# Eight tables instead of ten looked up on TensorE in the first block, with split tables passing through PSUM and one transpose moved

**Trace summary.** How to read it: one execution, slowest core, us unless ns; L and a number is a source line. 1 busy time by engine, 2 the same in 40 slices (tenths; PEclk the granted TensorE clock), 3 DMA queues, 4 the chain that set the end, 5 groups by cost and what they waited for, 6 DMA issues and landing times.

```text
span 372.7 us, 14278 instructions
## 1 busy us (share of the span) xinstructions
PE 335.1 (90%) x6320; PEld 318.3 (85%) x6320; DVE 267.4 (72%) x508; ACT 103.7 (28%) x211; POOL 250.0 (67%) x263
## 2 busy tenths in 40 slices
PE   0465869799999999999999999999999999999996
PEld 0455859699889998899889998899889998899985
DVE  3999939669585995679575995679575995673221
ACT  2334314022241233122241233122341233122331
POOL 5878877777777777777777777777777677750000
PEclk9999876899999999999999999999999999999999
DMA  6966652424413333323413343323423242310000
GB/s 211 297 205 198 206 180 65 109 55 108 116 54 84 86 106 92 85 60 102 120 54 87 80 107 90 85 65 97 120 56 86 73 112 85 86 42 0 7 0 2
DMA packets 20141, 36.10 MB, mean 97 GB/s; under 512 B 6077, under 2 KB 9021, under 8 KB 20124
## 3 DMA queue, kind: packets, MB, share of 16 engines
q1 hardware_dynamic: 11932, 19.12, 18.3%
q0 software_dynamic: 8192, 16.79, 16.1%
HBM read 35.88 MB, written 0.01 MB: 96 GB/s over the span
## 4 chain that ended last, share of the span: by engine, by line
PE 82%; DVE 11%; issue 3%; ACT 2%; DMA 1%; SPq 0%; DVEq 0%
PE lk L318 18%; PE lk L320 18%; PE gm L342 14%; PE mx L365 12%; PE mx L375 8%; PE tp L330 7%; DVE onehot L517 7%; PE mx L360 3%; DVE table_lo L503 3%; DMA idb<-in_id_columns_dram 1%; ACT eT L435 1%; PE mx L352 1%; ACT featsT L442 1%; DVE gram_i L522 0%; ACT eT L424 0%
## 5 line engine op out<-in xcount | busy, mean ns | idle before, releaser
L296 POOL DMA_INDIRECT rows<-in_tbl_dram,ids_sb x256 | 249.2, 974 | 81.2 <-issue 73.8
L517 DVE TENSOR_SCALAR onehot<-idb,row_of 128x513 fp32r<-128x513 int32 x320 | 211.3, 744 | 21.9 <-PE lk L320 17.4
L318 PE MATMUL lk<-onehot,table_hi 128*128 128x256 f32 x640 | 160.2, 290 | 23.7 <-DVE table_lo L503 23.7
L320 PE MATMUL lk<-onehot,table_lo 128*128 128x256 f32 x640 | 156.0, 284 | 0.0
L318 PEld LDWEIGHTS lk<-onehot,table_hi 128*128 128x128 f32 x640 | 123.0, 192 | 24.7 <-issue 24.5
L320 PEld LDWEIGHTS lk<-onehot,table_lo 128*128 128x128 f32 x640 | 122.8, 192 | 0.2
L424 ACT ACTIVATE eT<-lk 128x512 f32<-128x512 f32 x40 | 26.6, 665 | 154.2 <-PE lk L320 154.2
L522 DVE STREAM_TRANSPOSE gram_i<-gm 128x864 f32<-128x864 f32 x16 | 17.3, 1083 | 69.1 <-PE gm L342 69.1
L342 PE MATMUL gm<-eT 128*27 128x27 f32 x4096 | 53.1, 195 | 10.0 <-issue 4.1
L342 PEld LDWEIGHTS gm<-eT 128*27 128x27 f32 x4096 | 44.5, 105 | 18.8 <-issue 14.9
L365 PE MATMUL mx<-featsT,weights 117*128 117x128 f32 x384 | 54.8, 279 | 1.0 <-ACT featsT L442 0.2
(11 more groups left out here) (24 smaller groups left out, 76.6 us busy)
## 6 DMA issues: line engine op xcount, KB each, us to landing
idb<-in_id_columns_dram SPq DMA_DIRECT2D x40, 258.0 KB
weights<-in_tbl_dram SPq DMA_DIRECT2D x10, 512.0 KB, 5.6
rows<-in_tbl_dram,ids_sb POOLq DMA_INDIRECT x256
dT<-in_r_dense_features_dram SPq DMA_DIRECT2D x16, 64.0 KB
weights<-in_W_top_dram SPq DMA_DIRECT2D x1, 702.0 KB
weights<-in_W_top_dram SPq DMA_DIRECT2D x1, 512.0 KB, 3.8
h1T<-in_W_top_dram SPq DMA_DIRECT2D x1, 256.0 KB, 8.9
weights<-in_W_top_dram SPq DMA_DIRECT2D x1, 256.0 KB, 3.1
```

The lines of the kernel that those rows point to most:

```text
L296: pool.indirect_dma_start(rows[t % T][:, x - NM, :], None, tables[f], bass.IndirectOffsetOnAxis(ids_sb[:, t, f:f + 1], 0)).then_inc(rows_i ...
L318: pe.matmul(lk[q % 2][:, h, :], table_hi[:, j, c, :], onehot[q % HOT][:, c, BS * h:BS * h + BS], start=(c == 0), stop=False)
L320: last_mm = pe.matmul(lk[q % 2][:, h, :], table_lo[:, j, c, :], onehot[q % HOT][:, c, BS * h:BS * h + BS], start=False, stop=(c == VC - 1))
L517: dve.tensor_scalar(onehot[q % HOT][:, c, 0:IDP * IDW], idb[n % 2][:, :, 0:IDW], row_of[:, c:c + 1], None, ALU.is_equal).then_inc(onehot_o ...
```

**Timings so far.**

| what | value |
|---|---|
| time, median of 3 runs | 372.99 us (370.8 to 373.57) |
| the profiled execution's own time / its span | 374.52 / 372.7 us |
| TensorE matmuls busy (PE) | 335.1 us, 90% |
| VectorE busy (DVE) | 267.4 us, 72% |
| GpSimd busy (POOL) | 250.0 us, 67% |
| ScalarE busy (ACT) | 103.7 us, 28% |
| one table's high part on ScalarE (L416), mean | 1059 ns |
| one copy of four transposed tables on ScalarE (L435), mean | 624 ns |
| TensorE idle before a lookup (L318), released by the subtraction L503 | 23.7 us |

**Reference program.**

```python
e = jnp.stack([tbl_0[ids[:, 0]], ..., tbl_25[ids[:, 25]]], axis=1)      # (2048, 26, 128)
sd = jnp.einsum('bfd,bd->bf', e, dense)
ss = jnp.einsum('bfd,bgd->bfg', e, e)
z = jnp.concatenate([dense, sd, ss[:, iu, ju]], axis=1)                 # iu, ju: upper triangle
h = jnp.concatenate([z, dense], axis=1)                                 # 607 columns
h = jnp.maximum(h @ W_top1 + b_top1, 0.0)                               # 607 x 512
h = jnp.maximum(h @ W_top2 + b_top2, 0.0)                               # 512 x 256
y = h @ W_top3                                                          # 256 x 1
```

**Patch.** Block 0 looks up eight of the ten small tables on TensorE (`NM0 = 8`). The two others (tables 17 and 18 of the reference, places 8 and 9) are gathered for its two tiles by GpSimd, into memory of `gram_i` and `feats[1]`, and transposed by `turn_extra`. They are still split in block 0, behind the first tile's product, since the later blocks look them up. In TensorE's loop this is chosen by branches on the loop's register. For the first eight tables ScalarE writes the high part twice, once to PSUM (in banks of `gm` and `mx`) and once to SBUF, and VectorE subtracts the one in PSUM. In every block the transpose `turn(s, 1, 3)` goes from in front of `layer1` to between its two halves, with ScalarE's copies ordered to match.

```diff
+    NM0 = 8
+    PAIRS, PAIRS0 = NM // 2, NM0 // 2
...
+        mx_banks = pb("mx", [P, 2, 4, P])
+        mx = [mx_banks[:, j, :, :] for j in range(2)]
+        hi_for_low = [gm[:, :, :].rearrange("p i f -> p (i f)"), mx_banks[:, :, :, :].rearrange("p j m b -> p (j m b)")]
...
+        extra = [gram_i[:, :, :].rearrange("p g f -> p (g f)"), feats[1][:, :]]
...  GpSimd, ahead of the 16 gathers of tiles 0 and 1
+                    for j, f in enumerate(LOOKED[NM0:]):
+                        pool.indirect_dma_start(
+                            extra[t][:, D * j:D * j + D], None, tables[f],
+                            bass.IndirectOffsetOnAxis(ids_sb[:, t, f:f + 1], 0)
+                        ).then_inc(extra_in[t], 16)
...  TensorE
+            def turn_extra(i):
+                pe.wait_ge(looked_copied, 4)
+                pe.wait_ge(extra_in[i], 16 * (NM - NM0))
+                for j in range(NM - NM0):
+                    last_mm = pe.transpose(lk[0][:, i, P * j:P * j + P], extra[i][:, D * j:D * j + D], ident[:, :])
+                last_mm.then_inc(extra_turned, 1)
...
+            def layer1(t, i, half):
+                if half == 0:
+                    pe.wait_ge(h2_taken, t + 1)
+                for m in (2 * half, 2 * half + 1):
...
             def any_block(s):
-                for q in range(PAIRS):
+                for q in range(PAIRS0):
                     look_up_pair(s, q)
...
                 with pe.If(s > 0):
-                    layer1(T * s - 1, 1)
+                    look_up_pair(s, PAIRS0)
+                with pe.If(s < 1):
+                    turn_extra(0)
+                turn(s, 0, FILLS - 1)
+                with pe.If(s > 0):
+                    layer1(T * s - 1, 1, 0)
+                    layer1(T * s - 1, 1, 1)
                 gram(s, 0)
+                with pe.If(s < 1):
+                    turn_extra(1)
                 turn(s, 1, 0)
                 turn(s, 1, 1)
                 with pe.If(s > 0):
                     layer2(T * s - 1)
                 turn(s, 1, 2)
                 turn_feats(T * s, 0)
-                turn(s, 1, 3)
                 pe.wait_ge(w1s_ok, 1)
                 pe.wait_ge(w1_in, 16)
-                layer1(T * s, 0)
+                layer1(T * s, 0, 0)
+                turn(s, 1, 3)
+                layer1(T * s, 0, 1)
                 gram(s, 1)
...  ScalarE
             def table_high(j):
                 act.wait_ge(raw_in[RAW_AT[j]], 16 * RAW_COUNT[j])
+                if j < NM0:
+                    if j >= 2:
+                        act.wait_ge(lo_ok, j - 1)
+                    act.activation(hi_for_low[j % 2].bitcast(fp32r), raw_table(j), ACT.Copy).then_inc(hi_for_low_ok, 1)
                 act.activation(table_hi[:, j, :, :].rearrange("p c d -> p (c d)"), raw_table(j),
                                ACT.Copy).then_inc(hi_ok, 1)
...  block 0
+            extra_out(0)
+            items_out(0, FILLS - 1)
             dense_out(0)
+            table_high(8)
+            table_high(9)
+            extra_out(1)
             items_out(1, 0)
             items_out(1, 1)
             feats_out(0)
             items_out(1, 2)
             act.wait_ge(b1_in, 16)
+            h1_out(0, "h1a", (0, 1))
             items_out(1, 3)
             dense_out(1)
-            h1_out(0, "h1a", (0, 1))
             h1_out(0, "h1b", (2, 3))
...  VectorE
             def table_low(j):
-                dve.wait_ge(hi_ok, j + 1)
-                dve.tensor_tensor(table_lo[:, j, :, :].rearrange("p c d -> p (c d)"), raw_table(j),
-                                  table_hi[:, j, :, :].rearrange("p c d -> p (c d)").bitcast(fp32),
+                if j < NM0:
+                    dve.wait_ge(hi_for_low_ok, j + 1)
+                    high = hi_for_low[j % 2]
+                else:
+                    dve.wait_ge(hi_ok, j + 1)
+                    high = table_hi[:, j, :, :].rearrange("p c d -> p (c d)").bitcast(fp32)
+                dve.tensor_tensor(table_lo[:, j, :, :].rearrange("p c d -> p (c d)"), raw_table(j), high,
                                   ALU.subtract).then_inc(lo_ok, 1)
...
-            for q in range(PAIRS):
+            for q in range(PAIRS0):
                 compare_ids(0, q)
                 table_low(2 * q)
                 table_low(2 * q + 1)
+            dve.wait_ge(lo_ok, NM0 - 1)
+            dve.memset(gm[:, :, :].rearrange("p i f -> p (i f)"), 0.0).then_inc(gram_turned, 1)
+            table_low(8)
+            table_low(9)
             dve.wait_ge(w1s_in, 16)
             dve.wait_ge(w1d_in, 16)
             dve.tensor_tensor(w1s, w1s, w1d, ALU.add).then_inc(w1s_ok, 1)
```

More of the change, by code:

```diff
@@ L71, in dlrm_tower_kernel @@
     NM = len(LOOKED)
-    PAIRS = NM // 2
+    NM0 = 8
+    PAIRS, PAIRS0 = NM // 2, NM0 // 2
     RAW = 3
@@ L79, in dlrm_tower_kernel @@
     order = slot_order(F)
-    assert PAIRS == 5 and ITEMS == 27
+    assert PAIRS == 5 and PAIRS0 == 4 and ITEMS == 27
     Z = F * (F + 1) // 2
@@ L95, in dlrm_tower_kernel, with pairs_before @@
     MADE = (2, 0, 1, 3, 4)
-    pair_order = [(0, q) for q in range(PAIRS)] + [(s, q) for s in range(1, S) for q in MADE]
+    pair_order = [(0, q) for q in range(PAIRS0)] + [(s, q) for s in range(1, S) for q in MADE]
     pair_at = {what: i for i, what in enumerate(pair_order)}
+    def pairs_before(s):
+        return PAIRS0 + PAIRS * (s - 1) if s > 0 else 0
     def made_with(s, q):
@@ L143, in dlrm_tower_kernel @@
         gm = pb("gm", [P, GT, SLOT])
-        mx = [pb(f"mx{j}", [P, 4, P]) for j in range(2)]
+        mx_banks = pb("mx", [P, 2, 4, P])
+        mx = [mx_banks[:, j, :, :] for j in range(2)]
+        hi_for_low = [gm[:, :, :].rearrange("p i f -> p (i f)"), mx_banks[:, :, :, :].rearrange("p j m b -> p (j m b)")]
         ids_first_in = sem("ids_first_in")
@@ L165, in dlrm_tower_kernel @@
         hi_ok = sem("hi_ok")
+        hi_for_low_ok = sem("hi_for_low_ok")
         lo_ok = sem("lo_ok")
@@ L169, in dlrm_tower_kernel @@
         looked_copied = sem("looked_copied")
+        extra_in = [sem(f"extra_in{i}") for i in range(T)]
+        extra_turned = sem("extra_turned")
+        extra_copied = sem("extra_copied")
         turned = sem("turned")
@@ L179, in dlrm_tower_kernel @@
         y_ok = sem("y_ok")
[L182 to L185, removed]
+        W2 = 2 * VC * D
+        assert (ZC + 1) * N1 <= W2 and M1 * N2 <= VC * D
+        w1 = weights[0:ZK, 0:ZC * N1].rearrange("p (k n) -> p k n", k=ZC)
+        w1s = weights[:, ZC * N1:(ZC + 1) * N1]
         w2 = weights[:, W2:W2 + M1 * N2].rearrange("p (k n) -> p k n", k=M1)
         w1d = h1T[:, :, :].rearrange("p m b -> p (m b)")
+        extra = [gram_i[:, :, :].rearrange("p g f -> p (g f)"), feats[1][:, :]]
         def raw_table(j):
-            return weights[:, VC * D * RAW_AT[j]:VC * D * RAW_AT[j] + VC * D]
+            at = VC * D * RAW_AT[j]
+            return weights[:, at:at + VC * D]
         def raw_slot_free(eng, j):
@@ L246, in _ @@
                     load_ids(0, 3)
-                if j == 7:
-                    load_ids(0, 4)
             raw_slot_free(sp, 7)
@@ L331, in turn @@
                 last_mm.then_inc(turned, 1)
+            def turn_extra(i):
[4 more added lines that the diff above has]
+                last_mm.then_inc(extra_turned, 1)
             def gram(s, i):
+                pe.wait_ge(extra_copied, i + 1)
                 pe.wait_ge(looked_copied, PAIRS * s + PAIRS + 1)
@@ L353, in turn_feats @@
                 last_mm.then_inc(mx_filled, 1)
-            def layer1(t, i):
-                pe.wait_ge(h2_taken, t + 1)
-                for m in range(M1):
+            def layer1(t, i, half):
+                if half == 0:
+                    pe.wait_ge(h2_taken, t + 1)
+                for m in (2 * half, 2 * half + 1):
                     out = mx[1 - m // 2]
@@ L408, in _ @@
             turn_feats(N - 1, 1)
-            layer1(N - 1, 1)
+            layer1(N - 1, 1, 0)
+            layer1(N - 1, 1, 1)
             layer2(N - 1)
@@ L419, in looked_out, with extra_out @@
             def looked_out(s, q):
-                act.wait_ge(looked_up, PAIRS * s + q + 1)
+                act.wait_ge(looked_up, pairs_before(s) + q + 1)
                 if q == 0 and s > 0:
                     act.wait_ge(gram_done, T * s)
-                act.activation(eT[:, :, 2 * q:2 * q + 2],
-                               lk[q % 2][:, :, :].rearrange("p f n -> p n f"), ACT.Copy).then_inc(looked_copied, 1)
+                act.activation(eT[:, :, 2 * q:2 * q + 2], lk[q % 2][:, :, :].rearrange("p f n -> p n f"),
+                               ACT.Copy).then_inc(looked_copied, 2 if (s, q) == (0, PAIRS0 - 1) else 1)
+            def extra_out(i):
+                act.wait_ge(extra_turned, i + 1)
+                act.activation(eT[:, P * i:P * i + P, NM0:NM],
+                               lk[0][:, i, :].rearrange("p (f n) -> p n f", n=P), ACT.Copy).then_inc(extra_copied, 1)
             def dense_out(t):
```

(20 more changed lines are left out.)

**Estimate beforehand.** VectorE was taken to set the pace in block 0, and TensorE to run almost without a gap afterwards. 373.0 - 4.2 (block 0) + 2.8 (moved turn, all blocks) = 371.6 us, range 367.5 to 375.5.

**Effect.** Run time went up by 1.5%.

The kernel after takes 377.42 us (median of 4 runs, 376.67 to 379.5), the kernel before 372.42 us in the same comparison: ratio 1.0147, 95% interval 1.0098 to 1.0195. The change makes the kernel slower, by 5.0 us between the medians and 5.5 us by the ratio. The profiled execution has a span of 377.2 us against 372.7.

A forecast was written before the change was run, and what follows sets the result against it.

The forecast's parts named there:

- 4.2 us gained in block 0: Block 0: with two tables fewer looked up, the features' transpose starts at 54.7 us instead of 58.89; 4.2 us gained, not 7.5.
- 2.8 us lost in all blocks: All eight blocks: the moved turn no longer covers ScalarE's copy of the features; up to 3.5 us, counted as 2.8.
- this cost and its size, 0.44 us a block: Layer 1 in every block: its wait for ScalarE's copy grows by up to 0.44 us, 3.5 us in all.
- the small matmuls of the product may run closer after a pause: Products in all blocks: reason given for counting 2.8 us for the moved turn where the wait was up to 3.5.
- a discount of the wait from 3.5 to 2.8 us: All eight blocks: layer 1's added wait of up to 3.5 us, entered in the sum as 2.8.
- the way to the other side: TensorE's loop: skipped branches also interrupt its instruction supply, about 0.5 us a block, ending at 376 us; slower by over 1% 0.12.
- a wait of VectorE for ScalarE's late splitting: Block 0: ScalarE reaches the last two tables near 43.4 us; VectorE idles until then and subtracts until about 46.9.
- The splitting by way of PSUM: Block 0: ScalarE's splitting doubles to 2.1 us a table, held by its idle time; subtraction time stays the same.

**Why the prediction was wrong.**

The forecast was 371.6 us, slightly faster: 4.2 us gained in block 0, 2.8 us lost in all blocks. The kernel takes 377.42 us against 372.42, 1.5% slower, above the range. In the two traces block 0 gained 1.5 us and the stretch behind it lost 6.0.

**Main cause: the transpose of four gathered tables was moved away from where it covered ScalarE's copy of the features.** TensorE's order in each block was features' transpose, that turn (0.44 us), layer 1. Layer 1 needs the features that ScalarE copies out, and the turn filled that time. With this move alone made to the kernel before, it took 379.1 us, ratio 1.0173, as much as the whole loss. With the move undone in the kernel after, the ratio to the kernel before fell from 1.0147 to 1.0046. With another turn put into the gap and this one still between the halves of layer 1, the loss was gone (1.0012). The prediction named this cost and its size, 0.44 us a block (measured 0.43, 3.0 us in seven blocks).

**First step that failed: the later blocks were put at 2.8 us, "as the small matmuls of the product may run closer after a pause".** The measured 6.0 us are more than twice that: 3.0 of waiting, 2.0 in the second product of each block, and 1.1 in the first product with the pause of the branch behind it. The 256 small matmuls that make a tile's dot products did not run closer: the second such product of a block took 3.95 us instead of 3.62. In the block that was looked at, TensorE was interrupted in it twice in every 1.25 us, the spacing of GpSimd's gathers; with plain transfers in their place it took 2.3 us and the kernel 360.04 us. How much it loses depends on where it starts between two gathers: in 42 second products 3.50 to 3.73 us when it began up to 0.40 us behind a gather's start, 3.95 to 4.04 when 0.50 to 0.84. The moved turn shifted it from the one position to the other, so that the move alone lengthened a block by 0.73 us where the prediction had 0.35. The prediction had no row for a discount of the wait from 3.5 to 2.8 us. Which position the product would come to was chance, as far as the order of instructions tells.

**Second step that failed: the branch was left out of the sum.** The prediction had it only as the way to the other side, 0.5 us a block and 376 us. Passing by `turn_extra(1)` in blocks 1 to 7 left TensorE without work for 0.23 us (0.31 on its weight loads). Taking out that one branch shortened a block by 0.21 us, and by 0.50 us once the turn was back in its old place, the rest again in the products. The Trainium skill, "Runtime: NRT & Kernel Launch", section "Instruction fetch mechanics", says that a branch taken to a target outside the window of fetched instructions stalls the engine; the trace shows a stall behind a skip, without showing whether this is why. The skip behind the lookups showed none, so here one branch of the two cost time and the other did not; what decides that was not tried.

**Third step that failed: block 0, right at its middle, was wrong at its end.** Predicted were a first product near 43.5 us and a features' transpose at 54.7, after a wait of VectorE for ScalarE's late splitting; they came at 44.17 and 55.19, 3.7 us earlier than before where 4.2 had been forecast. But the prediction carried the 4.2 us to the end, and by block 1's first product only 1.5 us were left. From the features' transpose to the second product took 7.59 us against 6.03. Most of this goes with the clock. TensorE had been idle for 3.28 us ahead of it, and from 55 to 61 us its granted clock was 0.50, the 1.2 GHz level, under the features' transpose, layer 1's first half and the moved turn; before, the same level lasted to 62 us, but the features' transpose began only at 58.89. That is some 5.9 us of this stretch at half clock against 3.2, an estimate of 1.3 us lost from these rows. With the turn put back and one branch fewer the stretch still took 7.17 us, and 3.0 us were left at block 1. The stage moved forward by 3.7 us, and the return of the clock by only about 1. The amount is uncertain: with eight tables and the two costly edits taken out the traces differ by 3.0 us at block 1, the times of 10 and 20 runs by 1.1 us.

**The splitting by way of PSUM: right.** ScalarE's idle time held the second write, and a subtraction took 1.21 to 1.22 us, as before. What remains of the change, eight tables looked up in block 0 and the high parts by way of PSUM, is 0.4% faster than the kernel before (371.97 us, ratio 0.9964, interval 0.9935 to 0.9994) once the turn is back and the branch around `turn_extra(1)` is gone.

**What to carry to other kernels.**

On an engine that is busy to the end, every instruction between a producer's request and its use is cover. Before moving one, read from the timeline how long the other engine's answer takes; the work left in the gap must last at least that long. If something has to move, put another piece of independent work into its place: here the same split of layer 1 cost 1.7% without cover and nothing measurable with it.

Where an engine is interrupted at a fixed interval, as TensorE is here by the gathers, a piece of work can take 0.5 us more or less by its position alone (3.50 to 4.04 us for the same product). A small edit ahead of it then costs more or less than its own wait.

A gain in the first of many blocks counts once, and a pause of 0.2 to 0.4 us in the loop counts in every block. Weigh them in that order, and try the parts of a bundled change separately: this one held a gain of 0.4% and losses of 1.8%.

**What the runs showed of the hardware.**

GpSimd's gathers slow TensorE's small matmuls. A product of 256 matmuls and as many weight loads takes 2.3 us with no gathers running and 3.5 to 4.1 us with them, with pauses of 0.18 to 0.20 us at the gathers' spacing of 1.25 us. With plain transfers of the same size, issued by the same engine, the products of blocks 1 to 6 took 2.27 to 2.33 us. Over the kernel this is worth 19 us, several times what the change was about. Which part of a gather does it, the address work or the scattered rows, was not tried.

VectorE's subtraction with both operands in SBUF held up a gather, and with one in PSUM it did not. GpSimd's timeline in block 0, before (the subtractions ran from 11.75 to 14.10):

```profile
11.04 0.94 POOL L296 DMA_INDIRECT rows<-in_tbl_dram,ids_sb  x1 [0.30 <-issue]
12.29 2.63 POOL L296 DMA_INDIRECT rows<-in_tbl_dram,ids_sb  x1 [0.30 <-issue]
15.22 0.94 POOL L296 DMA_INDIRECT rows<-in_tbl_dram,ids_sb  x1 [0.30 <-issue]
```

and after, where two subtractions ran from 33.74 to 36.09:

```profile
33.49 0.95 POOL L315 DMA_INDIRECT rows<-in_tbl_dram,ids_sb  x1 [0.31 <-PE tp L349]
34.74 0.95 POOL L315 DMA_INDIRECT rows<-in_tbl_dram,ids_sb  x1 [0.30 <-issue]
36.00 0.94 POOL L315 DMA_INDIRECT rows<-in_tbl_dram,ids_sb  x1 [0.30 <-issue]
```

Five gathers of block 0 took 2.21 to 2.82 us before; with PSUM none beside those subtractions did, and the 36 gathers of block 0 end at 48.8 us where 32 had ended at 50.5. The Trainium skill, "SBUF — State Buffer", section "Who interferes with whom", states that a VectorE instruction with two SBUF inputs contends with a GpSimd instruction that reads SBUF, and one with at most one SBUF input does not; by that rule, the traces agree on these gathers, and the size of the effect varies. Two subtractions in the kernel after still read SBUF twice, from 45.00 to 47.36; the gathers that started at 44.76 and 46.01 beside them took 0.95 and 1.04 us (in the kernel with the turn put back, one that started at 43.51 beside the same pair took 1.96 us). The next one, at 47.35, took 1.44 us, beside an addition of two operands in SBUF from 47.28.
